# A fused decoder layer on eight cores: two early weight units loaded in row parts, and the segment operands made later

### What does this kernel compute?

```python
# x: (8, 112, 1024) float32, one batch entry per core
h = layernorm(x); h = h * rsqrt(mean(h*h) + eps) * norm_w
proj = einsum('bsd,od->bso', h, in_proj_w)          # gate 8192 | hBC 8192 + 2*8*128 | dt 128
hBC = silu(causal_conv(hBC, conv_w, conv_b))        # 4 taps; hid, B, C
dt = softplus(dt + dt_bias);  A = -exp(A_log) * dt
L = exp(segsum(A));  M = (C @ B^T) * L;  y = M @ (hid * dt) + Dp * hid
y = groupnorm(y * silu(gate)) * gnorm_w             # 8 groups of 1024
x = x + einsum('bsd,od->bso', y, out_proj_w)
x = x + softmax(layernorm(x) @ ctx^T) @ ctx         # ctx: (8, 375, 1024)
x = x + routed_sign_ffn(layernorm(x))               # sign(weight), 8 experts' scales
```

### Which lines change?

Unit 1 is still loaded first and whole. Units 0 and 2 then come in four parts of 32 rows each, part by part in turn (0, 2, 0, 2 and so on), each part adding 16 to its unit's semaphore; `landed(u)` gives the count at which a unit is whole, for the units that later share those two slots too. The loads from unit 3 on are as before. On GpSimd the memsets and selects that make seg_r and seg_l now wait until both halves of the weighed h have been written.

```diff
+        def landed(u):
+            return 16 * (u // RAW + 1 + (P // ROWS - 1) * (u % RAW in (0, 2)))
...
-            for u in (1, 0, *range(2, N_MIX)):
+            sp.dma_start(raw_slot(1), w_d[1]).then_inc(w_in[1], 16)
+            for r in (slice(n, n + ROWS) for n in range(0, P, ROWS)):
+                sp.dma_start(raw_slot(0)[r, 0:KD * P], w_d[0, r, 0:KD * P]).then_inc(w_in[0], 16)
+                sp.dma_start(raw_slot(2)[r], w_d[2, r]).then_inc(w_in[2], 16)
+            for u in range(3, N_MIX):
...
-                n = KD * P if u == 0 else UNIT
-                sp.dma_start(raw_slot(u)[:, 0:n], w_d[u, :, 0:n]).then_inc(w_in[u % RAW], 16)
+                sp.dma_start(raw_slot(u), w_d[u]).then_inc(w_in[u % RAW], 16)
...
             first_r = seg_r[:, 0, :].rearrange("c (h i) -> c h i", h=HB)
+            pool.wait_ge(h_copied, 2)
             nc.gpsimd.memset(first_r, 1.0).then_inc(seg_made, 1)
             nc.gpsimd.memset(seg_l[:], 1.0).then_inc(seg_made, 1)
...
-                    pe.wait_ge(w_in[u % RAW], 16 * (u // RAW + 1))
+                    pe.wait_ge(w_in[u % RAW], landed(u))
...
-                    act.wait_ge(w_in[u % RAW], 16 * (u // RAW + 1))
+                    act.wait_ge(w_in[u % RAW], landed(u))
```

More of the change, by code:

```diff
@@ L962, in in_count @@
                 s = (c0 + 4 + FFN_ORDER.index(u - N_MIX)) % RAW
-                return 16 * (len(range(s, N_MIX, RAW)) + 1)
+                return landed(s) + 16 * len(range(s, N_MIX, RAW))
             def slot(g, i):
```

### What does the profiler show before the change?

How to read it: one execution, slowest core, us unless ns; L and a number is a source line. 1 busy time by engine, 2 the same in 40 slices (tenths; PEclk the granted TensorE clock), 3 DMA queues, 4 the chain that set the end, 5 groups by cost and what they waited for, 6 DMA issues and landing times.

```text
span 399.0 us, 6625 instructions; the slowest of 8 cores (396.2 to 399.0 us)
## 1 busy us (share of the span) xinstructions
PE 385.2 (97%) x2379; PEld 297.0 (74%) x2379; DVE 353.9 (89%) x546; ACT 335.3 (84%) x444; POOL 64.0 (16%) x80
## 2 busy tenths in 40 slices
PE   5989999999999989999999999999999999999996
PEld 4846787668777867778777877787777877777675
DVE  4469899889999989999999999999999999997475
ACT  1269999989999789989799879997999899877741
POOL 4321111110210122012111111011201400116400
PEclk9999999999999999999999999999999999999999
DMA  7999999999999999999999899998999899699401
GB/s 176 291 342 336 318 342 341 332 337 342 335 339 332 341 337 332 328 338 318 296 340 345 302 308 326 337 359 260 309 347 345 291 297 333 248 219 333 164 2 46
DMA packets 17956, 119.34 MB, mean 299 GB/s; under 512 B 2662, under 2 KB 3183, under 8 KB 3847
## 3 DMA queue, kind: packets, MB, share of 16 engines
q1 hardware_dynamic: 16994, 118.05, 89.6%
q0 software_dynamic: 768, 0.84, 0.9%
q10 hardware_dynamic: 162, 0.03, 0.1%
HBM read 118.28 MB, written 0.63 MB: 298 GB/s over the span
## 4 chain that ended last, share of the span: by engine, by line
PE 67%; DMA 14%; DVE 10%; issue 4%; ACT 3%; SPq 0%; DVEq 0%; ACTq 0%
PE proj L447 27%; DMA raw<-in_w 14%; PE acc L532 14%; PE t_pre L555 6%; PE y_ps L635 4%; DVE w_lo L1327 3%; PE proj L459 3%; DVE conv L1414 2%; PE proj L464 2%; PE seg_ps L621 1%; PE acc L909 1%; PE proj L474 1%; PE t_pre L428 1%; DVE w_lo L1329 1%; PE t_mix L610 1%
## 5 line engine op out<-in xcount | busy, mean ns | idle before, releaser
L1329 DVE TENSOR_TENSOR w_lo<-raw,w_hi 128x2048 fp32r<-128x2048 f32 x48 | 108.5, 2290 | 2.2 <-ACT w_hi L958 2.2
L958 ACT CAST w_hi<-raw 128x2048 fp32r<-128x2048 f32 x48 | 91.4, 1911 | 6.5 <-DMA raw<-in_w 6.2
L447 PE MATMUL proj<-w_hi,h_hi 128*112 128x512 f32 x192 | 79.6, 415 | 0.0
L1319 DVE SCALAR_TENSOR_TENSOR w_lo<-raw,gnw,w_hi 128x1024 fp32r<-128x1024 f32 x64 | 79.0, 1291 | 0.2 <-ACT w_hi L949 0.2
L447 PE MATMUL proj<-w_lo,h_hi 128*112 128x512 f32 x192 | 75.7, 394 | 0.0
L447 PE MATMUL proj<-w_hi,h_lo 128*112 128x512 f32 x192 | 75.4, 393 | 0.0
L949 ACT ACTIVATE w_hi<-raw,gnw 128x1024 fp32r<-128x1024 f32 x64 | 70.1, 1149 | 1.5 <-DMA raw<-in_w 1.5
L1414 DVE SCALAR_TENSOR_TENSOR conv<-t_pre,par,conv 128x111 f32<-128x111 f32 (+2 forms) x240 | 59.5, 323 | 6.0 <-ACT conv L996 6.0
L401 POOL TENSOR_TENSOR skip<-hid,rows 112x512 f32<-112x512 f32 x16 | 22.4, 1402 | 188.4 <-ACT hid L1010 188.4
L532 PE MATMUL acc<-w_hi,y_hi 128*112 128x512 f32 x112 | 45.7, 408 | 0.9 <-DVE y_lo L1447 0.9
L532 PE MATMUL acc<-w_lo,y_hi 128*112 128x512 f32 x112 | 44.1, 394 | 0.0
(11 more groups left out here) (250 smaller groups left out, 606.5 us busy)
## 6 DMA issues: line engine op xcount, KB each, us to landing
raw<-in_w SPq DMA_DIRECT2D x108, 1024.0 KB, 17.7
raw<-in_ctx_t SPq DMA_DIRECT2D x1, 1504.0 KB, 16.9
raw<-in_ctx_n SPq DMA_DIRECT2D x1, 1500.0 KB
raw<-in_w SPq DMA_DIRECT2D x1, 512.0 KB, 12.0
decay<-in_x SPq DMA_DIRECT2D x2, 224.0 KB, 3.5
hid<-in_ffn_bias POOLq DMA_DIRECT2D x1, 448.0 KB, 10.3
out_x<-base SPq DMA_DIRECT2D x1, 224.0 KB, 2.4
out_x<-base SPq DMA_DIRECT2D x2, 112.0 KB, 1.8
```

Source lines behind the costliest of these rows:

```text
L447: mm = pe.matmul(dst, l[:, k, :], w(u)[:, cols(j)], start=first and j == 0 and n == 0, stop=last and j == len(k_tiles) - 1 and n == 2)
L958: nc.scalar.copy(hi_of(u)[:], raw_slot(u)).then_inc(hi_done, 1)
L1319: a = stt(lo_of(u)[:, c], raw_slot(u)[:, c], gnw[:, t:t + 1], hi_of(u)[:, c].bitcast(F32), ALU.mult, ALU.subtract)
L1329: tt(lo_of(u)[:], raw_slot(u), hi_of(u)[:].bitcast(F32), ALU.subtract).then_inc(lo_done, 1)
```

### How fast was the old version?

| what | value |
| --- | --- |
| time, median of 3 runs | 400.33 us (399.58 to 400.67) |
| the profiled execution | 400.75 us; span of its slowest core 399.0 us |
| spans of the cores | 396.2 to 399.0 us |
| busy share: TensorE, VectorE, ScalarE, GpSimd | 97%, 89%, 84%, 16% |
| DMA | 119.34 MB, mean 299 GB/s |
| chain that ended last, by engine | PE 67%, DMA 14%, DVE 10%, issue 4%, ACT 3% |

### What happened to the run time?

The kernel needs nearly the same time, 0.45% more.

The changed kernel takes 401.94 us in the median, the kernel before in the same rounds 400.24 us; the ratio is 1.0045, with a 95% interval of 1.0034 to 1.0057. It is slower by 0.45%, about 1.8 us, and lies outside the predicted range. The profiled execution took 401.44 us, the span of its slowest core, core 3, is 399.7 us.

What follows compares the result with a forecast made beforehand. In the first 20 us the kernel was taken to wait for its first weights, then TensorE. The sum, -0.3 + 0.2, about -0.1 us, gave 400.2 us, between 398.8 and 401.3, within 0.3% with a chance of 0.66.

Steps and rivals of the forecast that it cites:

- the parts move no bytes away and both units end near 17 us: Weight queue at the start: units 0 and 2, loaded in turn, both end near 17 us, dt's last part at 16.3.
- dt slips by 0 to 0.3 us: TensorE's start on dt: its last weights land at 16.3 us against a use at 16.18, a slip of 0 to 0.3.
- unit 1 lands earlier if the small parts crowd it less: First weight load: less crowding lands unit 1 earlier, bringing back at most 0.7 us plus 0.3 from the faster scaling.
- late segment operands let h come 0.3 us earlier, and nothing is won: GpSimd's memset leaves VectorE's scaling of y: h perhaps 0.3 us earlier, but it waits for unit 1, so no gain.
- an earlier unit 1: Rival at the start: unit 1 lands a microsecond earlier, the start moves about 1.3 us, to 399.0 us; faster had chance 0.22.

### Why was the prediction wrong?

In this section a time of landing or of a start is the mean over the 8 cores of one profiled execution. "The cores took so much longer" is the mean span of the cores, less that of the kernel before in the same rounds, with twice its standard error.

The main cause: parts of 32 rows that lie together are loaded at about two thirds of the rate of whole units (217 GB/s between 14 and 18 us, against 325), so the queue of weights falls about half a megabyte behind within 18 us (3.62 MB moved where the kernel before had moved 4.10), makes up only part of it before TensorE becomes the limit, and brings dt's weights 2 us later than the same parts with their rows spread do. With every fourth row in a part, and all else as in the change, the stream was back at 4.13 MB, dt began at 15.8 us instead of 17.8, the ratio fell from 1.0045 to 1.0020, and the cores took 0.5 us longer, within 0.25. With the whole change, in other rounds, they took 1.4 us longer, within 0.6. With little but the slow stream (parts of neighbouring rows, but dt's weights ahead of unit 2, GpSimd as before) they took 0.8 us longer, within 0.45, in the same rounds as that 1.4. That the layout of the rows sets the rate is shown, and that it costs time is shown by the means of the cores. How the lost time divides between the slow stream, the late dt and the early h is not shown, as the intervals overlap.

The Trainium skill, "SBUF — State Buffer", section "Door 1: The DMA port swizzle", says that partitions 0 to 31 reach only 8 of the 16 ports that DMAs write through, since bit 6 of the partition number picks the odd or the even ones, and gives 189 GB/s at 1 MiB and about 218 as the limit. The traces agree: 217 GB/s in the mean and 207 to 229 on one core for neighbouring rows, and 300 in the mean for parts whose rows are spread over both halves. That it is the writing side is not shown here: a part's rows lie together, or apart, both in the memory that they are read from and in the ring.

Why much of the shortfall lasts: the queue always has units outstanding (unit 45 is issued at about 140 us in both kernels and lands some 15 us later), whole units run at 336 GB/s between 18 and 100 us in the kernel before and at 339 in the changed one, and ScalarE goes on waiting for weights until about 180 us (2.2 us between 136 and 180 us in the kernel before and 1.7 in the changed one, mean of the cores). Unit 3 lands 1.0 us late, at 21.1 instead of 20.1, and unit 45 0.8 us late, at 155.4 instead of 154.6. This is ScalarE between 136 and 180 us on core 1 of the kernel before (who waited for whom: us in total, times, longest):

```profile
ACT w_hi L958 <- DMA raw<-in_w: 3.6, 5, 0.9
```

Part of it is made up, though: of the 0.48 MB missing at 18 us, 0.19 MB are missing at 100 us, with 31.42 MB moved by the changed kernel and 31.61 by the kernel before. In the rounds that scattered more, two experiments with whole loads had moved 31.2 and 31.3 MB by then, and four kernels with parts of neighbouring rows 30.8. From 180 us on TensorE is the limit and carries any lag to the end: from its start on the turned unit at about 180 us (a turned unit is the first of a group of channels, like unit 1) to the end of the core's span it is 218.9 us in the kernel before and 218.8 in the changed one, and the start itself moves from 179.2 to 180.0 us. Starts of the turned units on core 1 of the kernel before and core 3 of the changed one (timeline, two lines each):

```profile
180.04 0.26 PE L555 MATMUL t_pre<-h_all,raw 128*128 128x112 f32 x1
222.84 0.26 PE L555 MATMUL t_pre<-h_all,raw 128*128 128x112 f32 x1
```

```profile
180.97 0.26 PE L563 MATMUL t_pre<-h_all,raw 128*128 128x112 f32 x1
223.77 0.26 PE L563 MATMUL t_pre<-h_all,raw 128*128 128x112 f32 x1
```

Both step by 42.80 us, so the 0.93 us between these two cores stays.

Point by point:

- That the parts move no bytes away and both units end near 17 us: this is the step that failed. It took the rate of whole units for the parts, and so had no term for a slower stream. Between 14 and 18 us the queue moved 217 GB/s instead of 325; unit 2 landed at 18.8 us instead of 16.9, unit 3 at 21.1 instead of 20.1.
- That dt slips by 0 to 0.3 us: it slipped by 2.5 us, from 15.2 to 17.8. Unit 0's last part landed at 17.6 us and not at 16.3: the taking of turns alone, with the rows spread, gives 15.6, and the low rate adds 2.0. About a microsecond more was in the reading: the use at 16.18 us was that of one core, whose dt began later than the mean of 15.2. That dt ends up waiting for its landing was seen in kind and mis-sized.
- That unit 1 lands earlier if the small parts crowd it less: it landed later, at 11.4 us instead of 10.6. With spread rows it did land earlier, at 9.9: the neighbouring rows of the parts behind it held it up, not the number of parts.
- That late segment operands let h come 0.3 us earlier, and nothing is won: h came about 0.7 us earlier. Nothing was won, as said, and something was lost that the sum had no term for: TensorE idles longer right before unit 1's products and runs them more slowly. The 32 products took 6.1 us instead of 4.6. In the kernel before, TensorE was idle for at most 0.09 us right before them on seven cores, and their median weight load took 192 ns; on the core where it was idle for 0.54 us it took 333 ns. In the changed kernel it was idle for 0.24 to 2.98 us on all eight, and the load took 234 to 333 ns. On core 3 the granted clock was 0.50, that is 1.2 GHz, from 8 to 14 us: it fell after TensorE had idled for 2.57 us ahead of transposing y into h, and TensorE waited 1.49 us for unit 1 while it was low. That first idle time alone doesn't settle it, since core 1 of the kernel before idled for 2.58 us there and kept its clock of 1.00. With GpSimd's wait alone, and unit 1 on time, the products took 5.6 us; with the parts alone, h as before and unit 1 a microsecond late, 5.8.
- What the late dt costs. The prediction counted dt's slip at full price. With dt's weights third in the queue, whole, dt began 1.8 us late and the kernel was not measurably slower (0.998, 0.993 to 1.003). ScalarE, which had waited 2.9 us for weights between 18 and 48 us, then waited 0.03 us. With GpSimd's wait added, again without parts, dt began 1.2 us late and the cores took 0.6 us longer, within 0.3. So a late dt is in large part given back, because the engines behind it then wait less for weights. Which of the two early delays makes up the 0.6 us stays open, and so does the price of the full 2.5 us of the change; each delay alone was run only in rounds that scattered more.
- The range allowed for 1.1 us above the forecast, and slower had a chance of 0.12. The rival that was written down was an earlier unit 1; a slower stream wasn't weighed at all.

### What carries over to other kernels?

If an early load must be cut by rows, spread the rows of a part over all partitions rather than take blocks of neighbouring rows, and check the GB/s of the stretch and not only the DMA share, which stayed near 1 here at two thirds of the rate. When the weight stream sets the pace, ask of each change how many bytes it has moved by a given time: here a start of dt 1.8 us late cost nothing that could be measured, while of a stream 1.0 us late at the fourth unit 0.8 us was left when TensorE became the limit. Work moved off a shared stretch can uncover a wait, and here a TensorE that waited also ran its next products more slowly.

### What did the runs show of the hardware?

- With parts of 32 neighbouring rows in flight, the queue moved 217 GB/s in the mean of the cores, with parts of 32 rows spread by fours 300 GB/s, with transfers of equal number and size.
- Rows of 4 KB took nearly as long as rows of 8 KB: unit 0 at half width landed 3.0 us after unit 1, at full width 3.4 us, in the mean of the cores. The windows of core 1 of the kernel with the full unit 0 show 299 and 340 GB/s:

```profile
10.00:12.00 2.00, 2.00 (x11) 2.00 (x11) 1.71 (x3) 1.06 (x2) 1.93 (x4) 1.00 0.98 299
12.00:14.00 2.00, 2.00 (x18) 2.00 (x17) 1.74 (x3) 0.00 (x0) 1.86 (x2) 1.00 1.01 340
```

  and those of the kernel before, 190 and 270:

```profile
10.00:12.00 2.00, 1.91 (x9) 1.62 (x9) 1.87 (x5) 0.57 (x1) 1.93 (x3) 1.00 1.05 190
12.00:14.00 2.00, 2.00 (x11) 2.00 (x11) 1.12 (x1) 0.00 (x0) 1.42 (x2) 1.00 0.96 270
```

  Why is open.
- A memset on GpSimd more than doubled a scaling on VectorE. With the memset beside it the slower of the two scalings of y took 1214 ns (first line, the kernel before, core 1; durations are least, median, greatest), without it 545 ns (second, the changed kernel, core 3). On all 8 cores the two scalings together take 1.7 us in the kernel before and 1.0 us both in the changed kernel and with GpSimd's wait alone:

```profile
L1348 DVE TENSOR_SCALAR y<-decay,small x2: 548/881/1214, 6.8 to 7.2; 112x512 f32<-112x512 f32 x2
```

```profile
L1356 DVE TENSOR_SCALAR y<-decay,small x2: 540/542/545, 6.7 to 7.2; 112x512 f32<-112x512 f32 x2
```

  The Trainium skill, "SBUF — State Buffer", section "Who interferes with whom", says that VectorE in a two-port mode, which such a scaling can enter, and GpSimd lock each other out of a shared pair of ports for whole instructions. The trace agrees in that the scaling took 1214 ns beside the memset and 545 without it, and ended at 8.43 us, 0.28 us after the memset. Its record begins before the memset's, at 7.22 against 7.68 us, so the records alone don't say which of the two held the other.
- The granted clock in the records doesn't show every slow stretch. On core 0 of the changed kernel it reads 1.00 from 9 to 17 us, yet a weight load takes 333 ns there and 192 ns on core 4 of the kernel before. First the changed kernel, core 0:

```profile
L563 PEld LDWEIGHTS t_pre<-h_all,raw x32: 192/333/333, 10.8 to 17.0; 128*128 128x128 f32 x32
```

```profile
L555 PEld LDWEIGHTS t_pre<-h_all,raw x32: 186/192/192, 10.7 to 14.2; 128*128 128x128 f32 x32
```
